# Expert layer: the second layer's bias as vector additions, expert 0's tokens stored by the first stage, 52 slots instead of 53, columns requested two groups ahead

## The chip, the cores and the metric

The kernel runs on one core of a Trainium2 chip. The metric is the device time of one execution in microseconds: the median of the timed runs. The profile is of one further execution.

## The reference, cut to what matters

A patch embedding of 16 images (196 patches each) is joined with 512 text positions, giving 708 positions of 192 numbers for each of 16 items: 11328 tokens. A state-space layer and then a mixture-of-experts layer are added to it. The change touches only the second of these:

```python
route_prob = softmax(xt @ Ws + bs)            # 9 experts
p, routes  = max(route_prob), argmax(route_prob)
h   = gelu(einsum('td,edf->tef', xt, W1) + b1)          # 192 -> 768
out = einsum('tef,efd->ted', h, W2) + b2                # 768 -> 192, b2 is the second layer's bias
common, sel = out[:, 0, :], out[routes]
final = where(routes == 0, common, p * sel + (1 - p) * common)
```

Every token goes through expert 0 ("common"), and through the one expert that its route names. A token whose route is expert 0 needs only the common one, since the reference's `scaling` is 1.

## The kernel before, in words

The kernel is written by hand for five engines, each with its own program order, and semaphores between them (`wait_ge`, `then_inc`; `at_least` is a wait that is left out where its value is zero or below). It has four stages.

1. Patch embedding, up to about 180 us, and the preparation of the weights in two half-precision parts (high and low).
2. The state-space layer with the router, up to about 757 us: 30 groups of 3 tiles of 128 tokens. It leaves each token's row (normalised row, residual, and one more column) in `ffn_rows` and the transposed columns in `n_cols`, both in DRAM.
3. The common stage, 757 to 1075 us: the same 30 groups through expert 0. In group g TensorE computes the first layer of g (three units of 20 matmuls, L1798) and the second layer of g-1 (three tiles of 18 matmuls, L1811 to L1813, and one bias matmul, L1814) in the order first(0), first(1), second(0), second(1), first(2), second(2). ScalarE applies the gelu (L1005) and rounds it to the high half (L1008), VectorE forms the low half (L1497, `low_half`) and adds the weighted result to the residual (L1506, `add_common`). SyncE loads columns (L664, L665) and rows (L677) and stores the weighted sum and the route weight back to `ffn_rows` (L682). Beside it VectorE, GpSimd and TensorE work out the routing in a few steps tied to group numbers (`route_step`): in groups 5 to 13 VectorE marks places (L1434, L1436), GpSimd multiplies the marks (L828, L830), and TensorE adds them up one group later (L1778).
4. The slot stage, 1075 us to the end: the tokens sorted by expert into slots of 256, each slot of one expert. GpSimd gathers the rows of a slot (L839) two slots ahead and scatters the results to the output (L847). TensorE computes the first layer (30 matmuls, L1847), transposes the next slot's rows (L1855), and computes the second layer of the slot before (36 matmuls, L1867 to L1869, and two bias matmuls, L1871). VectorE forms the low halves (L1537), copies the transposed tokens (L1546, L1547) and mixes (L1553). All slots are computed, whether tokens fill them or not: `SLOTS` is a constant, the most that 9 experts can need.

The bias matmul in both stages has a constant row as its stationary operand (`g_scale_row`) and the two halves of the bias in two rows of `b2h`; it runs over all 128 rows of the array. The stationary operand of the matmuls ahead of it are the token columns.

What sets the order: each engine's program order alone. SyncE's order in the common stage is, in each group g, columns of g+1, store of g-1, rows of g+1 (`common_step`). Columns and rows have two buffers each, and a load waits for its buffer's last reader. In groups 18 to 27 the engines run a loop of two groups; the other groups are written out.

## Time and profile before

| | |
|---|---|
| median of 3 runs | 1464.6 us (1459.97, 1464.6, 1465.11) |
| the profiled execution | 1463.54 us, span 1461.8 us |
| mean granted TensorE clock | 0.961 of full |
| busy: TensorE, VectorE, ScalarE, GpSimd | 90%, 69%, 60%, 51% |
| DMA | 143.52 MB, mean 98 GB/s |

The span is the time from the first to the last instruction of the profiled execution; the run's own time is 1.74 us longer. A busy share is an average over four stages, so it is to be read by stage. Matmuls are pipelined: one of them shows about 0.25 us from start to end while the next starts about 0.08 us later, so what a matmul costs is read from the distance between starts, and not from its own duration. "Idle before" in a row is the time that the engine waited ahead of the instruction, and what ended it.

### The profile page before, as it was taken

How to read it: one execution, taken by the hardware profiler on the slowest of the kernel's cores; microseconds unless marked ns; L12 is line 12 of the kernel's file. 1: busy time of each engine (PE TensorE's matmuls, PEld its weight loads, DVE VectorE, ACT ScalarE, POOL GpSimd, SP SyncE). 2: the span in 40 equal slices, each digit the busy share in tenths (PEclk: the TensorE clock that was granted, in tenths of full speed). 3: DMA queues.
4: the chain of work that ended last, by engine and by line, in shares of the span. 5: the costliest groups of instructions: out<-in, count | busy, mean ns of one | idle time of the engine just before them, and what ended most of it. 6: DMA issues, size and time to landing. Idle time of an engine off the chain costs nothing.

```text
span 1461.8 us, 34395 instructions
## 1 busy us (share of the span) xinstructions
PE 1321.7 (90%) x11551; PEld 1109.1 (76%) x11551; DVE 1004.7 (69%) x2322; ACT 875.4 (60%) x1610; POOL 749.2 (51%) x848
## 2 busy tenths in 40 slices
PE   5976899898999898999969899999979999999996
PEld 5974677677777676777747677777759999999995
DVE  3765989899999999999825777644425555555553
ACT  2313578788887777887645444545535565655653
POOL 5002577777777777777720355100025565565653
PEclk9997999999999999999969999999989999999998
DMA  8975223333333331222131222233322233223231
GB/s 204 248 193 148 71 65 96 101 103 119 101 96 119 119 105 57 78 81 73 66 116 62 89 84 87 82 100 102 93 81 78 80 88 90 80 83 92 85 89 23
DMA packets 110134, 143.52 MB, mean 98 GB/s; under 512 B 11555, under 2 KB 89230, under 8 KB 109879
## 3 DMA queue, kind: packets, MB, share of 16 engines
q1 hardware_dynamic: 96936, 109.60, 24.8%
q0 software_dynamic: 12992, 32.28, 8.1%
q8 instruction: 74, 1.21, 0.3%
q14 instruction: 52, 0.42, 0.1%
q10 hardware_dynamic: 80, 0.00, 0.0%
HBM read 95.11 MB, written 48.45 MB: 98 GB/s over the span
## 4 chain that ended last, share of the span: by engine, by line
PE 55%; DVE 20%; issue 8%; DMA 7%; ACT 5%; POOL 3%; SPq 1%; DVEq 0%; POOLq 0%; ACTq 0%
PE ps L1847 12%; PE ps L1798 7%; PE ps L1647 5%; PE ps L1867 4%; PE ps L1869 4%; PE ps L1868 4%; DVE arena L1237 3%; PE ps L1669 3%; DMA arena<-in_L_ffn_W_dram 3%; PE ps L1679 2%; PE ps L1811 2%; DMA w_all<-in_x_dram 2%; PE ps L1813 2%; PE ps L1812 2%; DVE arena L1161 2%
## 5 line engine op out<-in xcount | busy, mean ns | idle before, releaser
L1537 DVE SCALAR_TENSOR_TENSOR arena<-arena,g_scale 128x512 f16<-128x512 f32 x159 | 119.3, 750 | 135.6 <-ACT arena L1021 135.6
L839 POOL DMA_INDIRECT arena<-ffn_rows,arena x106 | 109.5, 1033 | 187.6 <-issue 187.3
L1018 ACT ACTIVATE arena<-ps,inv_h 128x512 f32<-128x512 f32 x159 | 107.3, 675 | 155.6 <-PE ps L1847 155.6
L1847 PE MATMUL ps<-arena,w_all 128*128 128x256 f16 x1590 | 186.3, 275 | 1.9 <-DVE arena L1547 1.9
L1497 DVE SCALAR_TENSOR_TENSOR arena<-arena,g_scale 128x768 f16<-128x768 f32 (+1 forms) x90 | 92.8, 1039 | 128.8 <-ACT arena L1008 128.8
L1847 PEld LDWEIGHTS ps<-arena,w_all 128*128 x1590 | 154.9, 98 | 22.8 <-issue 2.3
L847 POOL DMA_INDIRECT out_dram<-arena x106 | 107.6, 1015 | 125.2 <-DVE arena L1553 106.9
L1005 ACT ACTIVATE arena<-ps,inv_h 128x768 f32<-128x768 f32 (+1 forms) x90 | 79.9, 888 | 148.6 <-PE ps L1798 148.6
L1798 PE MATMUL ps<-arena,w_all 128*128 128x384 f16 (+1 forms) x900 | 157.5, 328 | 11.1 <-DMA arena<-n_cols 11.1
L1867 PE MATMUL ps<-w_all,arena 128*128 x636 | 156.5, 246 | 1.0 <-DVE arena L1553 1.0
L1869 PE MATMUL ps<-w_all,arena 128*128 x636 | 156.5, 246 | 0.0
L1868 PE MATMUL ps<-w_all,arena 128*128 x636 | 156.5, 246 | 0.0
L532 POOL TENSOR_TENSOR arena<-arena 128x768 f32<-128x768 f32 x60 | 130.9, 2202 | 45.5 <-DVE arena L1262 45.5
L1669 PE MATMUL ps<-arena 128*128 128x64 f32 x1080 | 136.3, 277 | 0.4 <-DVE arena L532 0.4
L1798 PEld LDWEIGHTS ps<-arena,w_all 128*128 128x128 f16 x900 | 87.1, 98 | 64.4 <-issue 10.6
L1811 PE MATMUL ps<-w_all,arena 128*128 128x192 f16 x534 | 131.3, 246 | 1.4 <-issue 0.8
L1669 PEld LDWEIGHTS ps<-arena 128*128 128x128 f32 x1080 | 131.7, 195 | 0.9 <-DVE arena L532 0.7
L1813 PE MATMUL ps<-w_all,arena 128*128 128x192 f16 x534 | 131.3, 246 | 0.0
L1812 PE MATMUL ps<-w_all,arena 128*128 128x192 f16 x534 | 131.2, 246 | 0.0
L804 POOL TENSOR_TENSOR arena<-arena,D_bc 128x384 f32<-128x384 f32 x90 | 84.5, 965 | 69.8 <-DVE arena L1247 68.5
L1021 ACT ACTIVATE arena<-arena,g_scale 128x512 f16<-128x512 f32 x159 | 114.8, 722 | 5.2
L1237 DVE SCALAR_TENSOR_TENSOR arena<-arena,ps 128x768 f32<-128x768 f32 x120 | 111.3, 944 | 4.0 <-ACT arena L903 3.8
(287 smaller groups left out, 3428.1 us busy)
## 6 DMA issues: line engine op xcount, KB each, us to landing
ffn_rows<-arena SPq DMA_DIRECT2D x30, 576.0 KB, 3.6
arena<-in_txt_dram SPq DMA_DIRECT2D x128, 96.0 KB
arena<-in_L_ffn_W_dram SPq DMA_DIRECT2D x18, 576.0 KB, 6.0
w_all<-in_x_dram SPq DMA_DIRECT2D x16, 588.0 KB
n_cols<-arena SPq DMA_DIRECT2D x30, 288.0 KB, 3.2
arena<-n_cols SPq DMA_DIRECT2D x30, 288.0 KB, 3.1
ffn_rows<-arena SPq DMA_DIRECT2D x29, 289.5 KB, 2.7
arena<-ffn_rows SPq DMA_DIRECT2D x29, 288.0 KB, 2.9
```

The lines of the kernel that those rows point to most:

```text
L532: return eng.tensor_tensor(M_all[:, k].rearrange("p h (n j) -> p h n j", j=TIMES), g, d, ALU.mult)
L1237: dve.scalar_tensor_tensor(dst, dst, 1.0, ps[0:n, b:b + 2, 0:384], ALU.add, ALU.mult).then_inc(silu_done, 1)
L1537: dve.scalar_tensor_tensor(g_lo[t.par][:, cs, :], g32[i].rearrange("p (c t) -> p c t", c=2), g_scale[:, 0:1], g_hi[t.par][:, cs, :], ALU.m ...
L1669: last = nc.tensor.matmul(ps[:, Y_BANK[k], h * HEADDIM:(h + 1) * HEADDIM], M_all[:, k, h, :], xs[prv.par][:, k, h * HEADDIM:(h + 1) * HEAD ...
L1798: last = nc.tensor.matmul(o, W[0:n, 0, c * P:(c + 1) * P], r, start=m == 0, stop=m == 4)
L1811: nc.tensor.matmul(o, hi, W2hi[:, 0, c, :], start=c == 0, stop=False)
L1812: nc.tensor.matmul(o, hi, W2lo[:, 0, c, :], start=False, stop=False)
L1813: nc.tensor.matmul(o, lo, W2hi[:, 0, c, :], start=False, stop=False)
L1847: last = nc.tensor.matmul(o, W[0:n, bass.ds(e, 1), c * P:(c + 1) * P], r, start=m == 0, stop=m == 4)
L1867: nc.tensor.matmul(o, hi, wc(W2hi, c), start=c == 0, stop=False)
L1868: nc.tensor.matmul(o, lo, wc(W2hi, c), start=False, stop=False)
L1869: nc.tensor.matmul(o, hi, wc(W2lo, c), start=False, stop=False)
```

## The change

- The bias matmuls L1814 (one for each tile of the common stage) and L1871 (two for each slot) are gone, and with them `g_scale_row` and `b2h`. The bias, scaled, lies in DRAM as one row for each expert in full precision (`b2_rows`). Expert 0's row is spread over all partitions once (`b2_common`). In the common stage VectorE adds it to the residual rows (`add_bias`, three additions of 128x192 a group), ahead of `low_half(1)`. In the slot stage SyncE reads the slot's expert, loads that expert's row spread over 128 partitions (`b2_row`, four buffers), and VectorE adds it, weighted, to the two tiles of the slot before, ahead of `low_half(2)`.
- The common stage stores each tile's sum straight to the output too (`store_out`, three DMAs a group), and tokens whose route is expert 0 get no place in a slot. So the slots hold 8 experts: 52 slots instead of 53, and the routing's tables have 8 rows for 9.
- SyncE's order in a group becomes: store of g-1, the three output stores of g-1, columns of g+2, rows of g+1. The load of rows now waits for the output stores of its buffer as well. Its groups are all written out, with no loop.
- GpSimd waits for all output stores before its first gather.

The core of the diff (lines of the same kind and renamed sizes are left out):

```diff
...
-SLOTS = (TOKENS + EXPERTS * (SLOT - 1)) // SLOT
+OWN = EXPERTS - 1
+SLOTS = (TOKENS + OWN * (SLOT - 1)) // SLOT
...
@@ SyncE, common stage @@
                 at_least(sp, st_base[group.par], 16 * group.j)
+                at_least(sp, st_out[group.par], 16 * GT * group.j)
                 sp.dma_start(rows_[:, :, 0:D], dram[:, :, D:2 * D]).then_inc(ld_rows[group.par], 16)
...
+            def store_out(group):
+
+                for k in range(tiles_of(group)):
+                    tile = group.n * GT + k
+                    n0 = tile * POS_TILE + (N_PATCH if tile < TEXT_TILES else -N_TEXT)
+                    n = POS_TILE if tile < TEXT_TILES else min(POS_TILE, N_PATCH - n0)
+                    sp.dma_start(out[:, n0:n0 + n, :].rearrange("b n d -> n b d"),
+                                 c_rows[group.par][0:n * TIMES, k, 0:D]).then_inc(st_out[group.par], 16)
+
             def common_step(group):
                 nxt, prv = group.shift(1), group.shift(-1)
-                if valid(nxt):
+                if group.n < 0:
                     load_cols(nxt)
+                    load_cols(group.shift(2))
                 if valid(prv):
                     store_base(prv)
+                    store_out(prv)
+                if group.n >= 0 and valid(group.shift(2)):
+                    load_cols(group.shift(2))
                 if valid(nxt):
                     load_c_rows(nxt)
 
-            common_pipeline(sp, common_step)
+            for n in range(-1, GROUPS + 1):
+                common_step(Group(n // 2, n % 2))
+
+            sp.wait_ge(rt_done, 1)
+            for n in range(SLOTS):
+                t = Group(n // SLOTS_AT_ONCE, n % SLOTS_AT_ONCE, SLOTS_AT_ONCE)
+                e = sp.value_load(expert_ids[0:1, n:n + 1], min_val=1, max_val=EXPERTS - 1)
+                at_least(sp, bias_added, 2 * (n - SLOTS_AT_ONCE + 1))
+                sp.dma_start(b2_row[t.r], b2_rows[bass.ds(e, 1), :].to_broadcast([P, D])).then_inc(f_bias[t.r], 16)
...
@@ GpSimd, ahead of the gathers @@
+            pool.wait_ge(st_out[0], 16 * GT * (GROUPS // 2))
+            pool.wait_ge(st_out[1], 16 * (GT * (GROUPS // 2) - 1))
...
@@ VectorE, common stage @@
+                def add_bias():
...
+                    for k in range(tiles_of(prv)):
+                        dve.scalar_tensor_tensor(c_rows[prv.par][:, k, 0:D], b2_common[:, :], c_w[prv.par][:, k:k + 1],
+                                                 c_rows[prv.par][:, k, 0:D], ALU.mult, ALU.add).then_inc(c_bias, 1)
...
                 low_half(0)
+                add_bias()
                 low_half(1)
...
@@ VectorE, slot stage, between the copies and low_half(2) @@
+                if slot_valid(prv):
+                    dve.wait_ge(f_rows[prv.r], 32 * (prv.j + 1))
+                    dve.wait_ge(f_bias[prv.r], 16 * (prv.j + 1))
+                    for k in range(2):
+                        base = tok_row[prv.r][k][:, D:2 * D]
+                        dve.scalar_tensor_tensor(base, b2_row[prv.r], tok_row[prv.r][k][:, 2 * D:ROW_W], base, ALU.mult, ALU.add).then_inc(bias_added, 1)
                 low_half(2)
...
@@ TensorE @@
-                    nc.tensor.matmul(o, g_scale_row[:, :], b2h[:, 0, :], start=False, stop=True).then_inc(c2_mm, 1)
+                    last.then_inc(c2_mm, 1)
...
-                    for k in range(2):
-                        nc.tensor.matmul(ps[:, 5 + k, 0:D], g_scale_row[:, :], b2h[:, bass.ds(ep, 1), :], start=False, stop=True).then_inc(two_mm, 1)
+                            last = nc.tensor.matmul(o, hi, wc(W2lo, c), start=False, stop=c == FCH - 1)
+                            if c == FCH - 1:
+                                last.then_inc(two_mm, 1)
```

In the rows of program order below an operation's line number is that of its own kernel; digits in names are left out (`b_rows` is `b2_rows`, `b_common` is `b2_common`, `out_dram` the output).

SyncE in the common stage, two groups of the kernel before:

```order
L682 DMA ffn_rows<-arena 128x3x193 [waits base_done]
L677 DMA arena<-ffn_rows 128x3x192 [waits st_base0]
L664 DMA arena<-n_cols 128x1152 [waits c1_mm]
L665 DMA arena<-n_cols 64x384
L682 DMA ffn_rows<-arena 128x3x193 [waits base_done]
L677 DMA arena<-ffn_rows 128x3x192 [waits st_base1]
```

The same place in the changed kernel (L689 is the store, L697 the output stores, L670 and L671 the columns, L684 the rows):

```order
L689 DMA ffn_rows<-arena 128x3x193 [waits base_done]
L697 DMA out_dram<-arena 8x16x192 x3
L670 DMA arena<-n_cols 128x1152 [waits c1_mm]
L671 DMA arena<-n_cols 64x384
L684 DMA arena<-ffn_rows 128x3x192 [waits st_out0,st_base0]
L689 DMA ffn_rows<-arena 128x3x193 [waits base_done]
```

The columns stood behind the rows, which wait for the store to land; they now stand ahead of them, behind three output stores.

VectorE in one slot of the kernel before (L1537 is the low half, L1546 and L1547 the copies, L1553 the mix):

```order
L1537 SCALAR_TENSOR_TENSOR arena<-arena,g_scale 128x512 [waits two_mm,hi_done] x2
L1546 COPY arena<-ps 128x768 [waits hid_mm,fx_mm]
L1547 COPY arena<-ps 64x256
L1537 SCALAR_TENSOR_TENSOR arena<-arena,g_scale 128x512 [waits two_mm,hi_done]
L1553 SCALAR_TENSOR_TENSOR arena<-ps,arena 128x192 [waits f_out0_0,two_mm]
L1553 SCALAR_TENSOR_TENSOR arena<-ps,arena 128x192 [waits f_out1_0,two_mm]
```

And in the changed kernel:

```order
L1576 SCALAR_TENSOR_TENSOR arena<-arena,g_scale 128x512 [waits two_mm,hi_done] x2
L1585 COPY arena<-ps 128x768 [waits hid_mm,fx_mm]
L1586 COPY arena<-ps 64x256
L1592 SCALAR_TENSOR_TENSOR arena<-arena 128x192 [waits f_bias0,f_rows0]
L1592 SCALAR_TENSOR_TENSOR arena<-arena 128x192
L1576 SCALAR_TENSOR_TENSOR arena<-arena,g_scale 128x512 [waits two_mm,hi_done]
L1599 SCALAR_TENSOR_TENSOR arena<-ps,arena 128x192 [waits f_out0_0,bias_added,two_mm]
L1599 SCALAR_TENSOR_TENSOR arena<-ps,arena 128x192 [waits f_out1_0,bias_added,two_mm]
```

Two additions (L1592) stand between the copies and the third low half; everything else keeps its place.

## Rows read from the trace of the kernel before

**Rows 1.** Stages: busy time and count by engine, granted clock, DMA share, GB/s.

```profile
...
760.00:1069.00 309.00, 294.14 (x2632) 231.61 (x2633) 180.81 (x305) 159.22 (x179) 62.32 (x18) 0.99 0.28 88
...
1100.00:1440.00 340.00, 339.56 (x3710) 320.04 (x3709) 178.77 (x350) 200.72 (x301) 203.62 (x199) 1.00 0.30 85
```

**Rows 2.** The chain that ended last, slot stage: start, us, engine and line.

```profile
...
1099.09 3.30 PE ps L1847 x30
...
1438.19 3.30 PE ps L1847 x30
```

**Rows 3.** TensorE, order of time: start, us, instruction; one second-layer tile.

```profile
...
999.85 0.25 PE L1811 MATMUL ps<-w_all,arena 128*128 128x192 f16 x1
...
1001.33 0.25 PE L1814 MATMUL ps<-b2h,g_scale_row 128*128 128x192 f16 x1
1001.41 1.79 PE L1798 MATMUL ps<-arena,w_all 128*128 128x384 f16 x10
```

**Rows 4.** The page, its groups: the first layer of the common stage.

```profile
...
L1798 PE MATMUL ps<-arena,w_all 128*128 128x384 f16 (+1 forms) x900 | 157.5, 328 | 11.1 <-DMA arena<-n_cols 11.1
```

**Rows 5.** TensorE, order of time: three of its idle times, with their releasers.

```profile
...
760.71 11.01 PE L1798 MATMUL ps<-arena,w_all 128*128 128x384 f16 x50 [4.90 <-DMA arena<-n_cols]
...
790.61 3.44 PE L1798 MATMUL ps<-arena,w_all 128*128 128x384 f16 x20 [2.02 <-DMA arena<-n_cols]
...
855.65 1.09 PE L1778 MATMUL ps<-arena 128*128 128x212 bf16 x10 [1.72 <-POOL arena L830]
```

**Rows 6.** Waits from 820 us: us in total, times, longest.

```profile
...
PE ps L1778 <- POOL arena L830: 7.4, 5, 2.4
```

**Rows 7.** SyncE, order of time: DMAs of one group.

```profile
...
1016.29 0.40 SPq L682 DMA_DIRECT2D ffn_rows<-arena  x1
1019.23 0.38 SPq L677 DMA_DIRECT2D arena<-ffn_rows  x1
1020.25 0.35 SPq L664 DMA_DIRECT2D arena<-n_cols  x1
```

**Rows 8.** SyncE, text loads: issue time in ns, min/median/max.

```profile
...
L585 SPq DMA_DIRECT2D arena<-in_txt_dram x128: 588/589/1934, 102.1 to 587.1; - x128
```

**Rows 9.** DMA issues: count, KB each, median us to landing.

```profile
...
ffn_rows<-arena SPq DMA_DIRECT2D x29, 289.5 KB, 2.7
arena<-ffn_rows SPq DMA_DIRECT2D x29, 288.0 KB, 2.9
...
h_rows<-w_all POOLq DMA_DIRECT2D x1, 144.0 KB, 8.0
```

**Rows 10.** VectorE, order of time: one group of the common stage.

```profile
...
1016.02 0.28 DVE L1516 TENSOR_SCALAR arena<-weights,neg_inv_out,inv_out 128x3 f32 x1
...
1018.22 1.02 DVE L1497 SCALAR_TENSOR_TENSOR arena<-arena,g_scale 128x768 f16<-128x768 f32 x1 [1.79 <-ACT arena L1008]
1019.87 1.02 DVE L1497 SCALAR_TENSOR_TENSOR arena<-arena,g_scale 128x768 f16<-128x768 f32 x1 [0.63 <-ACT arena L1008]
```

**Rows 11.** VectorE, groups by line: busy us, mean ns, idle before.

```profile
...
L1553 DVE SCALAR_TENSOR_TENSOR arena<-ps,arena 128x192 f32<-128x192 f32 x106 | 39.4, 413 | 40.5 <-PE ps L1871 40.5
...
L1450 DVE SCALAR_TENSOR_TENSOR arena<-arena 128x106 f32<-128x106 f32 x1 | 0.3, 270 | 0.0
```

**Rows 12.** GpSimd, order of time: the second routing step of two groups.

```profile
...
837.76 2.97 POOL L830 TENSOR_SCALAR arena<-arena 128x1060 bf16<-128x1060 bf16 x1
...
850.85 4.66 POOL L830 TENSOR_SCALAR arena<-arena 128x1060 bf16<-128x1060 bf16 x1
```

**Rows 13.** VectorE, order of time: beside the longer of these.

```profile
...
850.82 1.94 DVE L1497 SCALAR_TENSOR_TENSOR arena<-arena,g_scale 128x768 f16<-128x768 f32 x2
```

**Rows 14.** The chain, between the stages: the last store, the gather.

```profile
...
1075.03 2.04 DMA ffn_rows<-arena
1079.59 3.10 DMA arena<-ffn_rows,arena
```

**Rows 15.** VectorE, order of time: the mix of one slot.

```profile
...
1105.81 0.74 DVE L1553 SCALAR_TENSOR_TENSOR arena<-ps,arena 128x192 f32<-128x192 f32 x2 [0.71 <-PE ps L1871]
```

More of the change, by code:

```diff
@@ L299, in build_kernel @@
         row_p1 = rt.take(1)
-        seg0, count, before, total_e, tiles_e, tile_end, slot0 = [rt.take(EXPERTS) for _ in range(7)]
-        slot, is_pad = [rt.take(TILES) for _ in range(2)]
+        seg0, count, before, total_e, tiles_e, tile_end, slot0 = [rt.take(OWN) for _ in range(7)]
+        slot, is_pad, is_common = [rt.take(TILES) for _ in range(3)]
         slot_q, slot_i = [rt.take(TILES // 2).bitcast(bf16) for _ in range(2)]
@@ L1768, in count_experts @@
                 pe.wait_ge(rt_g, 6)
-                nc.tensor.matmul(ps[:, 6, 0:EXPERTS], earlier_rows[:, :], count, start=True, stop=True)
-                nc.tensor.matmul(ps[:, 6, 16:16 + EXPERTS], ones[:, :], count, start=True, stop=True).then_inc(rt_count, 1)
+                nc.tensor.matmul(ps[:, 6, 0:OWN], earlier_rows[:, :], count, start=True, stop=True)
+                nc.tensor.matmul(ps[:, 6, 16:16 + OWN], ones[:, :], count, start=True, stop=True).then_inc(rt_count, 1)
             def add_tiles(j):
```

80 lines of the change are left out of this document (44 added, 36 removed).

## The prediction, made before the changed kernel had run

> **What bounds the kernel now.** I read the windows by stage first, since busy shares over the whole span mix four stages, then the chain, then who ends TensorE's idle time. In the slot stage TensorE is busy 339.56 of 340.00 us at a granted clock of 1.00 of full (the 2.4 GHz level) [rows 1]: nothing else ends a slot. The chain runs on it alone there: from the first layer of slot 2 (1099.09) to that of slot 52 (1438.19) are 50 slots, 339.10 / 50 = 6.78 us each [rows 2]. In the common stage TensorE is busy 294.14 of 309.00 us [rows 1]. Of its idle time 11.1 us end with columns from DRAM [rows 4], of which 4.90 us are the very first load [rows 5] and 6.2 us come later, and 7.4 us in 5 waits end with GpSimd's multiplication in the routing [rows 6]. Between the stages TensorE waits for a chain of last store, gather, first transposes [rows 14]. The two stages before are left alone: there only VectorE loses a fill of `b2h` and a few small preparations, which I cost at nothing.
>
> **The bias matmuls.** Starts tell the cost: from the first L1811 of a tile (999.85) to the next unit (1001.41) 19 matmuls pass [rows 3], 1.56 / 19 = 0.082 us each, the bias matmul L1814 among them. A slot has two: 52 x 2 x 0.082 = 8.5 us, all on the path, as TensorE has no idle time there. The common stage has 89: 7.3 us. I take this only for the groups outside the routing's chain (below), 62 of 89, so 5.1 us.
>
> **One slot fewer.** 6.78 us [rows 2], whole: the slots are computed whether filled or not, and the last ones pass at the same pace as the others. Slots together: 8.5 + 6.8 = 15.3 us less. Expert 0's tokens are no longer gathered and scattered, but GpSimd's DMAs are not what a slot waits for, so that is worth nothing in time.
>
> **Additions in the slots.** The trace has no addition of 128x192 with everything in SBUF. Nearest: the mix of the same width from PSUM, 413 ns, and the same operation from SBUF on 106 columns, 270 ns [rows 11]. These are the bounds; I take 0.33 us, as the width adds to the narrow one. Two a slot are 0.66 us. VectorE is busy 178.77 of 340 us [rows 1], and ahead of the mix it idles 0.71 us [rows 15]: the additions stand just before the low half ahead of the mix, so they fill that hole. TensorE needs the third low half and the mix only a slot later. Their cover is TensorE's own 6.6 us; cost nothing, and at the upper bound 0.83 - 0.71 = 0.12 us of a later mix, still covered. The bias row is requested when the slot four before it is done with its buffer, some 20 us ahead; no transfer of the trace comes near that (8.0 us is the longest I hold against it [rows 9]).
>
> **Additions in the common stage.** Three a group, 1.0 us (0.8 to 1.2), between the first and second low half. VectorE idles 1.79 us ahead of the first and 0.63 us ahead of the second low half [rows 10]; the second comes some 0.4 us later, the third waits for ScalarE anyway. VectorE's 180.81 us [rows 1] become 211 of about 300. Cost nothing outside the routing.
>
> **The routing's chain.** In nine groups VectorE marks, GpSimd multiplies twice, TensorE adds up one group later, and every second time TensorE waits for GpSimd (1.72 us in [rows 5]; 7.4 us in 5 waits [rows 6]). A matmul taken out of a group that ends in such a wait gives its time to the wait. And the multiplication itself is stretched by VectorE: 2.97 us alone, 4.66 us [rows 12] with two low halves of 1.94 us beside it [rows 13], so 1.69 us, 0.85 for each. The three additions will fall between these two low halves, 1.0 us more of the same kind (two operands from SBUF); in that proportion the multiplication grows by 0.8 us. Five such cycles: +4.0 us. Against it go the three bias matmuls that lie inside each cycle's chain, 5 x 3 x 0.082 = 1.2 us, and shorter marks (104 columns for 106, 2% of some 8 us on the chain, five times: 0.8 us). Net +2.0 us; bounds -2.2 (the 27 matmuls gained in full, no stretch) and +6.
>
> Rows 12 and 13 show that the two engines hinder each other in part. The Trainium skill, page "SBUF — State Buffer", section "Who interferes with whom", says that a VectorE instruction with two SBUF inputs contends with a GpSimd instruction that reads SBUF, and that whichever comes second blocks fully. By that rule an addition that comes second would stand until the multiplication's end; the trace does not bear that out for the low halves, which took 0.97 us each beside it. The sum would be as in the second rival below.
>
> **Columns two groups ahead.** In SyncE's queue the columns came behind the rows, and those behind the landing of the store: 1016.29, 1019.23, 1020.25 [rows 7]. Now they come behind the store (0.40) and three output stores. A text load has the output store's access pattern and takes 0.59 us to issue [rows 8]: 1016.29 + 0.40 + 1.77 = 1018.46. In the groups where the waits are (written out, columns right behind the rows at about +3.3 us) this is 1.1 us earlier. It is the same point of the pipeline, so the "two groups" buy 1.1 us and no more. Three of the later waits (2.02 us in [rows 5] is the longest) lose 1.1 us each: 3.3 us less; bounds 0 (the stores' 288 KB ahead in the queue eat it) and 6.2.
>
> **Rows behind the output stores.** The row load now waits for the output stores too: last one issued about 1018.5, landing 2.7 us later as the base store does [rows 9], 1021.2; rows there 2.9 us on [rows 9], 1024.1. VectorE asks for them one group after 1016.02 [rows 10], at 309 / 30 = 10.3 us a group at 1026.3: 2.2 us spare, and 1.79 us of idle time behind [rows 10]. Cost nothing.
>
> **Between the stages.** The last sum starts a chain of store (1075.03, 2.04 us) and gather [rows 14]. The gather now waits for two output stores issued behind that store: 0.40 + 2 x 0.59 = 1.6 us later than the store's own issue, and landing like it; GpSimd took some time from landing to start, which stays. I take +1.3 us, bounds 0.3 and 4.
>
> **Sum.** -15.3 - 5.1 + 2.0 - 3.3 + 1.3 = -20.4 us, on the profiled execution's 1463.54 us: 1443.1. That execution lies 1.1 us under the median shown; I forecast 1443.5 us.
>
> **Rivals.** First: the common stage gives nothing. VectorE's additions cost there what the matmuls free, in the early routing groups too, where it works through wide tables: -15.3 + 1.3 = -14.0, 1449.5 us. For it: the columns' waits follow VectorE's late sums. Against: VectorE idles 40% of that stage. Chance 0.17.
>
> Second: full blocking. In each of the nine routing groups an addition stands until the multiplication ends, up to 3 us, and VectorE's next low half behind it: -20.4 - 2.0 + 9 x 2 = -4.4, 1459 us (the page's rule above). Against it: the low halves passed. Chance 0.03.
>
> Third: more than forecast. The columns' waits vanish and the routing is not stretched: -15.3 - 7.3 - 6.2 + 0.6 = -28.2, 1435.5 us. Chance 0.10.
>
> Fourth, slower than before: the output stores land late, and the row load behind them. With the spare time above, a landing past 2.7 + 2.2 + 1.8 = 6.7 us puts the excess into each of 30 groups. The one write to DRAM that took so long landed in 8.0 us [rows 9], from another queue in the crowded start; that would be 1.3 x 30 = 39 us: -20.4 + 39, some 1482 us. It decides for slower from 7.4 us on. Against it: stores of three times the size land in 2.7 us. Chance 0.03.
>
> Fifth: the change does less than it says in the queue. The output stores' packets (768 B each) delay columns by half a microsecond in the 20 ordinary groups: +10 us, 1453.5 us. Chance 0.07.
>
> **How the numbers follow.** The forecast has 0.60 with a range of its own from 1439 to 1448. With the first and third rival that is 0.87; the range 1435 to 1450 holds some 0.82. The measurement can tell about 0.5%, 7.3 us. Faster by more than that (under 1457.3): 0.93; within: 0.04; slower: 0.03.
>
> **What would show it.** Right: a slot period of 6.61 us in the chain, 52 slots; TensorE still busy all of the slot stage; ordinary common groups shorter by 0.25 us; the multiplication at 5.3 us or so where it was 4.66; the first gather about 1.3 us further from VectorE's last sum than before; column waits after the first down from 6.2 to about 3 us. Wrong: VectorE waiting for rows or bias rows, TensorE waiting for a low half, an addition of several microseconds beside a GpSimd instruction, or a slot period above 6.65 us.

## The result, and the profile after

The changed kernel takes 1453.57 us (median of 5 runs, 1451.33 to 1454.35), the kernel before in the same comparison 1465.11 us (1459.97 to 1465.46). The ratio is 0.9917, with a 95% interval of 0.9904 to 0.9931: faster by 0.8%, some 12 us. The forecast was 1443.5 us in a range of 1435 to 1450, so the direction was right and the size was not: of about 20 us that were to go, 12 went. The profiled execution took 1451.33 us with a span of 1449.6 us; that of before had a span of 1461.8 us and the same mean granted clock, 0.961. The difference of 12.2 us between the two spans can be laid out stage by stage, from starts in the two traces:

| stretch | before, us | after, us | difference | forecast |
|---|---|---|---|---|
| start to the first layer of the common stage | 760.71 | 759.36 | -1.4 | 0 |
| from there to the issue of the last base store | 314.3 | 303.7 | -10.6 | -6.4 |
| last base store to the first layer of slot 0 | 9.5 | 13.4 | +3.9 | +1.3 |
| first layer of slot 0 to that of slot 51 | 346.9 | 350.2 | +3.4 | -8.3 |
| the 53rd slot | 6.8 | none | -6.8 | -6.8 |
| last slot to the end | 23.6 | 22.9 | -0.7 | 0 |

The fourth line is the one to explain. TensorE lost two matmuls in each of these slots, 8.3 us in all, and the stretch became longer. The difference to the forecast, 11.7 us, is more than the whole miss; the common stage gave back some of it. The first two lines are to be read with care, as one trace differs from the next: in the traces of the experiments below, whose first stages are the same or nearly so, the first layer begins at 759.1 to 764.5 us, and where the common stage is the same too, the second stretch lasts 303.4 to 307.5 us.

The page of after, whose parts answer to [rows 4] and to the busy shares read first:

```profile
PE 1302.1 (90%) x11284; PEld 1084.9 (75%) x11284; DVE 1061.6 (73%) x2507; ACT 871.2 (60%) x1604; POOL 777.7 (54%) x844
...
L869 POOL DMA_INDIRECT arena<-ffn_rows,arena x104 | 141.1, 1357 | 183.7 <-DMA out_dram<-arena 152.2
...
L1844 PE MATMUL ps<-arena,w_all 128*128 128x384 f16 (+1 forms) x900 | 156.2, 326 | 9.0 <-DMA arena<-n_cols 9.0
```

The columns' waits went from 11.1 us to 9.0 us. The gather group is the costliest of GpSimd, and its mean of 1357 ns (before: 1033 ns) will turn out to be the key: neither its opcode nor its bytes were changed.

The windows of after, in the columns of [rows 1] (busy and count of TensorE, its weight loads, VectorE, ScalarE, GpSimd, then granted clock, DMA share, GB/s):

```profile
760.00:1069.00 309.00, 289.58 (x2595) 227.67 (x2593) 213.31 (x401) 160.44 (x180) 62.10 (x19) 0.99 0.40 118
...
1095.00:1395.00 300.00, 291.87 (x3142) 269.43 (x3140) 182.32 (x394) 173.69 (x261) 210.84 (x175) 1.00 0.39 99
```

In [rows 1] TensorE was busy 339.56 of 340.00 us of the slot stage. Now it idles 8.1 of 300 us at the same clock of 1.00, and its weight loads, 94% busy before, are at 90%. What it waits for stands in the waits of after, from 1060 us to the end (us in total, times, longest):

```profile
PE ps L1901 <- DMA arena<-ffn_rows,arena: 20.3, 15, 12.2
PEld ps L1901 <- DMA arena<-ffn_rows,arena: 15.4, 24, 1.9
```

One of the 15 waits, of 12.2 us, is the boundary between the stages; 14 more and the weight loads' 24 lie in the slots. The transposes of a slot's tokens wait for the gather of these tokens. The chain of after shows the same, where before it ran on TensorE alone [rows 2]:

```profile
1069.11 5.47 DMA arena<-ffn_rows,arena
1076.44 3.94 PE ps L1893 x20
...
1102.07 5.03 DMA arena<-ffn_rows,arena
...
1135.80 6.05 DMA arena<-ffn_rows,arena
```

A gather that needed 3.10 us in [rows 14] stands here with 5 to 6 us. GpSimd in order of time, with the start, us and idle time before (after; L877 is the scatter, L869 the gather):

```profile
1094.10 1.05 POOL L869 DMA_INDIRECT arena<-ffn_rows,arena  x1 [0.30 <-issue]
1095.46 2.31 POOL L869 DMA_INDIRECT arena<-ffn_rows,arena  x1 [0.31 <-issue]
1098.08 1.02 POOL L877 DMA_INDIRECT out_dram<-arena  x1 [0.30 <-issue]
...
1102.07 2.31 POOL L869 DMA_INDIRECT arena<-ffn_rows,arena  x1 [0.31 <-issue]
...
1108.99 2.24 POOL L869 DMA_INDIRECT arena<-ffn_rows,arena  x1 [0.31 <-issue]
...
1115.64 1.01 POOL L869 DMA_INDIRECT arena<-ffn_rows,arena  x1 [0.31 <-issue]
```

And VectorE beside it (L1592 the additions, L1576 the low half, L1599 the mix):

```profile
1095.49 0.73 DVE L1592 SCALAR_TENSOR_TENSOR arena<-arena 128x192 f32<-128x192 f32 x2
1096.15 0.73 DVE L1576 SCALAR_TENSOR_TENSOR arena<-arena,g_scale 128x512 f16<-128x512 f32 x1
...
1102.09 0.73 DVE L1592 SCALAR_TENSOR_TENSOR arena<-arena 128x192 f32<-128x192 f32 x2
...
1108.95 0.73 DVE L1592 SCALAR_TENSOR_TENSOR arena<-arena 128x192 f32<-128x192 f32 x2
...
1115.90 0.73 DVE L1592 SCALAR_TENSOR_TENSOR arena<-arena 128x192 f32<-128x192 f32 x2
```

The additions themselves take 0.33 us each, as forecast (the records overlap: the next instruction starts 0.66 us after the two). But the second gather of a slot, which starts within a tenth of a microsecond of them (1095.46 beside 1095.49, 1102.07 beside 1102.09, 1108.99 beside 1108.95), takes 2.24 to 2.31 us in these rows. In the whole trace 25 second gathers start between 0.08 us ahead of the additions and 0.04 us behind them, and take 2.24 to 2.37 us; one more, and one first gather, start later in VectorE's run and take 1.54 and 1.72 us. The one at 1115.64 started 0.26 us ahead of the additions at 1115.90 and took 1.01 us, as did all second gathers that started 0.15 us ahead or more (1.01 to 1.02 us). The excess of the group is 141.1 - 107.2 us (the second number is that of the first experiment) = 33.9 us, and these 27 of the 104 gathers make it up. With one held gather GpSimd's turn of two gathers and two scatters is 4 x (1.02 + 0.31) + 1.3 = 6.6 us, as long as TensorE's own slot: the spare time that GpSimd had in a slot before, 6.77 - 4 x 1.33 = 1.45 us, is gone, and each gather lands later. Not every slot pays: about half pass in 6.60 to 6.62 us, and the excess stands in the others, up to 8.39 us. That the phases shift until the gather falls ahead of the additions, and then meet again, is a reading of these starts.

### The profile page after: what moved, and what is told of

Same layout as the page of the kernel before. It is cut to its first block, busy times and chain, and to the rows that moved or that the text cites. A ratio compares the mean times of both kernels' runs of the same rounds, so it can differ in the third digit from the quotient of the medians.

```text
span 1449.6 us, 34351 instructions
## 1 busy us (share of the span) xinstructions
PE 1302.1 (90%) x11284; PEld 1084.9 (75%) x11284; DVE 1061.6 (73%) x2507; ACT 871.2 (60%) x1604; POOL 777.7 (54%) x844
## 4 chain that ended last, share of the span: by engine, by line
PE 38%; DVE 21%; issue 13%; DMA 10%; POOL 8%; ACT 7%; SPq 2%; DVEq 0%; POOLq 0%; ACTq 0%
PE ps L1844 7%; DMA arena<-ffn_rows,arena 5%; PE ps L1693 5%; DVE arena L1266 3%; PE ps L1715 3%; POOL arena L869 3%; PE ps L1725 3%; POOL out_dram L877 2%; PE ps L1893 2%; PE ps L1857 2%; PE ps L1859 2%; PE ps L1858 2%; DMA w_all<-in_x_dram 2%; DMA arena<-in_L_ffn_W_dram 2%; DVE arena L1190 2%
## 5 line engine op out<-in xcount | busy, mean ns | idle before, releaser
L869 POOL DMA_INDIRECT arena<-ffn_rows,arena x104 | 141.1, 1357 | 183.7 <-DMA out_dram<-arena 152.2
L1576 DVE SCALAR_TENSOR_TENSOR arena<-arena,g_scale 128x512 f16<-128x512 f32 x156 | 116.6, 748 | 135.4 <-ACT arena L1051 135.4
L1893 PE MATMUL ps<-arena,w_all 128*128 128x256 f16 x1560 | 181.5, 274 | 2.6 <-DVE arena L1586 2.6
L1893 PEld LDWEIGHTS ps<-arena,w_all 128*128 x1560 | 151.4, 98 | 22.5 <-issue 3.0
L877 POOL DMA_INDIRECT out_dram<-arena x104 | 105.5, 1015 | 94.5 <-DVE arena L1599 69.3
L1913 PE MATMUL ps<-w_all,arena 128*128 x624 | 153.5, 246 | 0.8 <-DVE arena L1599 0.8
L1915 PE MATMUL ps<-w_all,arena 128*128 x624 | 153.5, 246 | 0.0
L1914 PE MATMUL ps<-w_all,arena 128*128 x624 | 153.5, 246 | 0.0
```

Of the source, the lines that this page charges most:

```text
L869: pool.indirect_dma_start(tok_row[t.r][k], None, ffn_rows, bass.IndirectOffsetOnAxis(ap=row_ids[:, i:i + 1], axis=0), bounds_check=ROWS - ...
L877: pool.indirect_dma_start(out_rows, bass.IndirectOffsetOnAxis(ap=out_ids[:, i:i + 1], axis=0), mixed[t.par][k], None, bounds_check=TOKENS ...
L1893: last = nc.tensor.matmul(o, W[0:n, bass.ds(e, 1), c * P:(c + 1) * P], r, start=m == 0, stop=m == 4)
L1913: nc.tensor.matmul(o, hi, wc(W2hi, c), start=c == 0, stop=False)
L1914: nc.tensor.matmul(o, lo, wc(W2hi, c), start=False, stop=False)
L1915: last = nc.tensor.matmul(o, hi, wc(W2lo, c), start=False, stop=c == FCH - 1)
```

## The experiments

Each edit is against the changed kernel unless it says otherwise. "Slots" below is the time from the first first-layer matmul of slot 0 to the last one of the last slot's first layer (353.3 us after, over 52 slots; 356.7 us before, over 53); "gather" the mean of a gather. Kernels of a batch share their runs of the kernel before: 1466.69 us for the first four, 1466.09 us for the next four, 1464.63 us for the last four.

### Neither additions nor row loads in the slots

```diff
 VectorE, slot stage
-                if slot_valid(prv):
-                    dve.wait_ge(f_rows[prv.r], 32 * (prv.j + 1))
-                    dve.wait_ge(f_bias[prv.r], 16 * (prv.j + 1))
-                    for k in range(2):
-                        base = tok_row[prv.r][k][:, D:2 * D]
-                        dve.scalar_tensor_tensor(base, b2_row[prv.r], ...)
 SyncE
-            for n in range(SLOTS):
...
-                sp.dma_start(b2_row[t.r], b2_rows[bass.ds(e, 1), :].to_broadcast([P, D])).then_inc(f_bias[t.r], 16)
```

This leaves the second layer's bias of experts 1 to 8 out.

> The changed kernel without the slot stage's bias rows: no additions on VectorE and no row loads by SyncE there (that part of the bias is left out of the result). The changed kernel has 350.2 us from the first layer of slot 0 to that of slot 51 (51 periods, 6.87 us each) where TensorE's own work is 6.61 us, so 337 us. Theory S (the additions stretch one gather of a slot on GpSimd from 1.02 to 2.3 us, GpSimd is then full and rows come late) and theory L (the bias row loads, issued while the gathers' rows move, delay their landing) both expect 337 us here and a time some 13 us below the changed kernel's 1453.6, about 1440; a kernel that stays above 1448 would say that neither is the cause (one slot fewer and other tokens in the slots would be left). L also expects the first slot 8.8 us after the first gather to come back to about 6.5 us.

Measured: 1441.49 us, ratio 0.9844 (0.9812 to 0.9875). Slots 342.3 us, so 11.0 us less than after. The gather is back at 1031 ns:

```profile
L864 POOL DMA_INDIRECT arena<-ffn_rows,arena x104 | 107.2, 1031 | 183.6 <-DMA out_dram<-arena 152.1 <-issue 31.2 <-DVE arena L1587 0.3
```

Slot 0 starts 6.5 us after the first gather (after: 8.8 us). What was missing is in the additions and the row loads: without them the time is 2 us below the forecast, with the 52 slots, the store order and the common additions all in place.

### The additions alone, and the loads alone

Additions without loads: the rows of `b2_common` stand in for those of the slot's expert, which makes the bias of experts 1 to 8 a wrong one.

```diff
-                    dve.wait_ge(f_bias[prv.r], 16 * (prv.j + 1))
...
-                        dve.scalar_tensor_tensor(base, b2_row[prv.r], ...)
+                        dve.scalar_tensor_tensor(base, b2_common[:, :], ...)
```

> The slot additions stay, but take expert 0's row, already in SBUF, for every slot (the wrong expert's bias in the result), so SyncE's 52 row loads are gone. Theory S: the gathers stay stretched (mean above 1.3 us), slot 0 to 51 stays near 348 to 350 us, and about 1451 us (only the start of the stage gains 2 us). Theory L: gathers land in 3.2 us again, TensorE has no idle time, 337 us, about 1440.

Measured: 1451.48 us, ratio 0.9895 (0.9865 to 0.9926). Slots 349.9 us, and the gather is long without a single row load:

```profile
L864 POOL DMA_INDIRECT arena<-ffn_rows,arena x104 | 149.6, 1438 | 183.9 <-DMA out_dram<-arena 152.4 <-issue 31.5
```

Loads without additions (VectorE still waits for each row, and a load waits for the mixes of the slot four before instead of its additions; the bias of experts 1 to 8 is left out):

> The 52 bias row loads stay and VectorE still waits for them, but the additions are left out (no bias of the slots in the result). Theory S: no gather stretched (mean 1.02 to 1.04 us), slots at 6.61 us, 337 us, about 1442 (the late start of the stage stays). Theory L: landing stays at 3.5 us or more, slots near 6.87 us, about 1452.

Measured: 1445.12 us, ratio 0.9851 (0.9821 to 0.9881). Slots 342.8 us, gather:

```profile
L869 POOL DMA_INDIRECT arena<-ffn_rows,arena x104 | 107.4, 1032 | 183.9 <-DMA out_dram<-arena 152.5 <-issue 31.2 <-DVE arena L1594 0.3
```

Slot 0 starts 8.8 us after the first gather. So the two parts have two effects: additions stretch the gathers and cost 7.6 us over the slots (349.9 - 342.3); loads cost nothing there (0.5 us), but 2.3 us at the boundary. Together the slots are at 353.3 us, 3 us more than both effects added up; a held gather that also shares the queues with a row load lands later still. That last reason is argued and was not measured apart.

### The additions at the start of VectorE's slot step

```diff
             def slot_step(t):
                 nxt, prv = t.shift(1), t.shift(-1)
...
+                if slot_valid(prv):
...
                 low_half(0)
                 low_half(1)
...
-                if slot_valid(prv):
...
                 low_half(2)
```

The two waits and the two additions move together. The same operations, the same waits and the whole result, another place in VectorE's order.

> The whole result is computed; the two slot additions stand at the start of VectorE's slot step, ahead of the first low half, where VectorE idles 1.9 us and GpSimd is in the scatters, instead of right behind the copies where they meet the second gather. Theory S, if it is the meeting with the gather's first part that stretches it: gathers back to 1.03 us, slots near 6.61 us, about 1441. If any meeting with GpSimd's DMA instructions stretches them, the scatters grow instead (above 1.1 us in the mean) and the time stays near 1452. Theory L: no change, 1453.

Measured: 1445.39 us, ratio 0.9863 (0.9836 to 0.9891). Slots 343.5 us, gather 1032 ns. GpSimd and VectorE in order of time there (L1584 is the additions):

```profile
1105.84 1.01 POOL L869 DMA_INDIRECT arena<-ffn_rows,arena  x1 [0.31 <-issue]
...
1107.84 0.74 DVE L1584 SCALAR_TENSOR_TENSOR arena<-arena 128x192 f32<-128x192 f32 x2
```

The additions now run after the mix, 2.0 us from the second gather's start, and no gather is held. The windows over the same 300 us:

```profile
1095.00:1395.00 300.00, 298.20 (x3249) 280.40 (x3247) 191.16 (x407) 180.49 (x271) 185.84 (x181) 1.00 0.38 102
```

TensorE is busy 298.20 us where it was 291.87 us, though VectorE does as much as before. The cost was thus not VectorE's time, nor the loads, but the place of the additions beside a gather. 9.8 us of the slots came back by moving six lines.

### The additions behind the third low half

```diff
-                if slot_valid(prv):
...
                 low_half(2)
+                if slot_valid(prv):
...
```

> The whole result; of the changed kernel only the place of the two slot additions differs: behind the third low half, ahead of the mix. Second gathers that begin within 0.1 us of the first addition took 2.3 us, those that begin 0.15 us or more ahead of it 1.01 us, and in the kernel before a gather that begins 0.07 us ahead of a low half takes 1.02 us. If only the additions' kind (both inputs full precision in SBUF) holds a gather in its first tenth of a microsecond, gathers are back to 1.03 us, 337 to 340 us for slots 0 to 51, about 1442 to 1445. If the additions hold it at whatever point they meet it, they stay above 1.2 us in the mean and the time at 1450 or more.

Measured: 1446.34 us, ratio 0.9849 (0.9812 to 0.9885). Slots 344.4 us, gather 1043 ns. Here too the second gather has nearly always started before the additions do. It was enough that the low half stands between: the additions begin some 0.7 us later. One gather came 0.32 us ahead of them, in the middle of the low half, and took 1.95 us.

### One addition instead of two

```diff
                     for k in range(2):
+                        if k == 1:
+                            continue
```

(with the semaphore counted up by 2). The bias of a slot's second tile is left out. If the gather is held for VectorE's unbroken run of work behind the first addition, a held gather should be shorter by one addition, 0.33 us.

> One slot addition instead of two, at the changed kernel's place (half of the slot bias is left out). A held gather ended 2.28 us after the first addition began, which is the end of two additions (0.33 each) and the low half (0.67) and 0.93 us of its own. If it is held to the end of that unbroken run of operations, a held gather now takes 2.0 us (1.00 + 0.95); if it were held by the additions alone, 1.3 us, and before by 1.6 us.

Measured in a single run: 1447.44 us, slots 344.4 us, gather 1064 ns. A held one:

```profile
1113.70 1.92 POOL L869 DMA_INDIRECT arena<-ffn_rows,arena  x1 [0.31 <-issue]
```

and VectorE beside it (L1594 is the addition):

```profile
1113.65 0.40 DVE L1594 SCALAR_TENSOR_TENSOR arena<-arena 128x192 f32<-128x192 f32 x1
1113.98 0.74 DVE L1576 SCALAR_TENSOR_TENSOR arena<-arena,g_scale 128x512 f16<-128x512 f32 x1
```

Three gathers that start 0.04 to 0.05 us behind the addition take 1.91 to 1.92 us, where those with that start took 2.24 to 2.25 us beside two additions. The end of the one shown follows from the starts: the run of VectorE work ends at about 1113.65 + 0.33 + 0.67 = 1114.65, and the gather ends at 1115.62, 0.97 us later, about the time that a free one takes alone. So it does not progress slowly; it stands until the run is over. Besides these three only two later starts were held in this kernel (1.39 and 1.17 us), and the slots lost little.

A low half without an addition beside it can do this too, but only to a later start. In the kernel before a gather starts 0.02 us ahead of one in each slot, and takes its usual time; GpSimd's row and then VectorE's:

```profile
1104.34 1.02 POOL L839 DMA_INDIRECT arena<-ffn_rows,arena  x1 [0.30 <-issue]
...
1104.36 0.74 DVE L1537 SCALAR_TENSOR_TENSOR arena<-arena,g_scale 128x512 f16<-128x512 f32 x1
```

The same trace has a scatter that starts 0.31 us behind a low half, and it takes 1.31 us where its group has 1015 ns:

```profile
1279.05 0.75 DVE L1537 SCALAR_TENSOR_TENSOR arena<-arena,g_scale 128x512 f16<-128x512 f32 x1 [0.58 <-ACT arena L1021]
...
1279.36 1.31 POOL L847 DMA_INDIRECT out_dram<-arena  x1 [2.01 <-issue]
```

It ends at 1280.67, 0.95 us behind the end of the low half (1279.05 + 0.67). The other traces agree: gathers and scatters that start up to 0.09 us behind such a low half take 1.00 to 1.05 us, scatters that start 0.13 to 0.33 us behind it 1.50 down to 1.30 us, and two gathers that start 0.52 and 0.55 us behind it 1.11 and 1.13 us. So the additions seem to change the start from which a gather is held: 0.08 us ahead of them already, just where the second gather stood. Both operations have two operands from SBUF; why their windows differ was not tried. Nor is it the additions alone: with the additions first in the step, a gather that started 0.19 us behind two additions with no low half behind them took 1.10 us.

The Trainium skill, page "SBUF — State Buffer", section "Who interferes with whom", says that a VectorE instruction with two SBUF inputs contends with a GpSimd instruction that reads SBUF. The same page's section "Summary: rules for kernel authors" says that of such a pair the second one to issue blocks fully until the first finishes. The held gathers agree with the contention, with 2.31 us for 1.02 us. Which of the two comes second does not decide it here: gathers that started up to 0.08 us ahead of the additions were the ones held, and where a low half starts 0.02 us behind a gather neither is (0.74 us and 1.02 us).

### The bias row of the first slot requested later

On top of the additions at the start of the step:

```diff
             for n in range(SLOTS):
                 t = Group(n // SLOTS_AT_ONCE, n % SLOTS_AT_ONCE, SLOTS_AT_ONCE)
+                if n == 0:
+                    sp.wait_ge(f_rows[1], 32)
                 e = sp.value_load(expert_ids[0:1, n:n + 1], min_val=1, max_val=EXPERTS - 1)
```

SyncE requests no bias row until the tokens of slot 1 have landed.

> The whole result: the kernel with the slot additions at the start of VectorE's slot step, and SyncE's first bias row load held back until the rows of slot 1 have landed. Theory: the four first row loads, issued with the first gathers, delay the first slot by 2.3 us (first gather to first layer of slot 0 took 8.8 and 8.9 us in the kernels with the loads, 6.5 us in the two without). Expect 6.5 us there and some 2 us less than the 1445.4 of the kernel without this wait, about 1443. Rival: the delay comes from the output stores still landing, and stays at 8.8 us.

Measured: 1441.71 us, ratio 0.9823 (0.9789 to 0.9857). Slots 343.2 us, and slot 0 starts 6.6 us after the first gather (8.9 us without this line). So the other 2.3 us of the boundary are the first four bias rows. They leave SyncE's queue just as the first gather starts, as SyncE and GpSimd of after show in order of time:

```profile
1063.04 0.37 SPq L689 DMA_DIRECT2D ffn_rows<-arena  x1
...
1066.01 30.72 SPq L721 DMA_DIRECT2D arena<-b_rows  x6
```

```profile
1067.61 1.20 POOL L869 DMA_INDIRECT arena<-ffn_rows,arena  x1 [152.21 <-DMA out_dram<-arena]
```

Each is 96 KB and is needed only a slot later. This kernel computes the whole result and lies 12 us below the change under study, with intervals that do not touch (0.9789 to 0.9857, against 0.9904 to 0.9931).

### The slot's bias as matmuls again

52 slots, common additions and stores as changed, but `g_scale_row`, `b2h` and two matmuls per slot are back, and no row loads or additions are in the slots.

```diff
+                    for k in range(2):
+                        nc.tensor.matmul(ps[:, 5 + k, 0:D], g_scale_row[:, :], b2h[:, bass.ds(ep, 1), :], start=False, stop=True).then_inc(two_mm, 1)
...
-                if slot_valid(prv):
...
```

> The whole result: the changed kernel with the bias of the slots as two matmuls a slot again (high and low half, as in the kernel before), no slot additions and no row loads; the common stage with vector additions and output stores, and 52 slots, stay. TensorE's own work is then 6.77 us a slot: 51 x 6.77 = 345.3 us from slot 0 to slot 51, against 350.2 in the changed kernel and 337 without bias. Gathers 1.03 us. Expect 1440 (without bias) + 8.5 = 1449 us, some 4 us below the changed kernel: in the slots the additions, as placed, cost more than the matmuls they replace. Rival: no bias matmul is worth 8.5 us if something else ends a slot, then 1441.

Measured: 1447.93 us, ratio 0.9878 (0.9836 to 0.992). Slots 351.9 us, gather 1034 ns; TensorE is busy nearly as it was in [rows 1]:

```profile
1095.00:1395.00 300.00, 298.49 (x3252) 279.68 (x3251) 157.26 (x308) 176.19 (x264) 181.69 (x176) 1.00 0.30 85
```

Against it the slots with well-placed additions take 343.2 to 343.5 us: 8.4 to 8.7 us less, which is what the forecast had put on the removed matmuls (8.5 us). The pace says the same: most slots here pass in 6.77 us, as in the kernel before, and with the additions out of the way in 6.60 to 6.61 us. That term was right, only the additions' place had eaten it. Where they were put by the change, the slots take 353.3 us, so in that place they are worse than the matmuls by 1.4 us. The slots with matmuls took some 3 us more than was expected of them. The weight loads of the transposes waited 3.4 us, in 7 slots, for gathered rows (0.7 us once in the kernel before), though no gather was held; why these rows landed later is open.

### Columns behind the rows again

On top of the late first row (1441.71 us), as are the next two:

```diff
-                if group.n >= 0 and valid(group.shift(2)):
-                    load_cols(group.shift(2))
                 if valid(nxt):
                     load_c_rows(nxt)
+                if group.n >= 0 and valid(group.shift(2)):
+                    load_cols(group.shift(2))
```

> The whole result. Base of these four is the kernel with the slot additions first and the first row load late (1441.7). Here the columns stand behind the rows again in SyncE's order, and the rows wait for the output stores' landing. If the columns' place was worth something, TensorE waits for columns in ordinary groups: they are requested some 2.5 us later than in the base (the output stores' landing), where they have 2 us to spare, so about 0.5 us in each of 20 groups: 1450 to 1455. Rival: the place is worth 1 us or less a few times, and the time stays within 1441 to 1445.

Measured: 1472.13 us, ratio 1.0046 (1.0032 to 1.006), 30 us slower than with the columns in front, and far beyond either expectation. The waits of the common stage (9.4 us in 5 waits in the kernel that it builds on):

```profile
PE ps L1846 <- DMA arena<-n_cols: 31.0, 15, 4.9
```

SyncE in order of time, one group:

```profile
1017.06 1.93 SPq L697 DMA_DIRECT2D out_dram<-arena  x3
1021.24 0.36 SPq L684 DMA_DIRECT2D arena<-ffn_rows  x1
1021.65 0.48 SPq L670 DMA_DIRECT2D arena<-n_cols  x1
```

The base store of this group was issued at 1016.65. The row load stands until the output stores have landed, 4.6 us behind the base store where it was 2.9 us in [rows 7], and the columns stand behind it, 5.0 us for 4.0 us. The order of the columns was costed in the forecast as 1.1 us less in each of three waits. Its greater part is that it takes the columns out of the shadow of the new stores: without it the whole, even with the slots mended, is slower than the kernel before. The column waits explain some 22 of the 30 us; the granted clock from 930 to 1060 us was also lower, 0.97 for 1.00, and the rest was not laid out.

### The common stage without its output stores

```diff
                     store_base(prv)
-                    store_out(prv)
```

(and the waits for them). The output of every token not in a slot is left out.

> The base without the 89 output stores and all waits for them (expert 0's tokens are then missing in the output). Theory: they cost 1.5 us ahead of the first gather and about 1.5 us in later column requests at the groups that the routing makes late: 1438.5. If their packets hold up the columns and rows in every group: 1432 or less. If the kernel's own spread hides all: 1441.

Measured: 1436.07 us, ratio 0.9806 (0.979 to 0.9822), 5.6 us below the same kernel with its stores. Of the waits for columns only the first load is left:

```profile
PE ps L1842 <- DMA arena<-n_cols: 4.9, 1, 4.9
```

So the later column waits, 4.1 us in after and 4.5 us in the kernel that this one builds on, belong to the 89 output stores ahead of them. They issue in 0.64 us each where the forecast took 0.59 us.

### The common stage without its additions

Expert 0's bias is left out: `add_bias()` and the wait for it are gone.

> The base without the common stage's additions on VectorE (expert 0's second bias is left out of the result). The prediction had them cost 4 us through GpSimd's multiplications and nothing elsewhere; the changed kernel's multiplications took 2.92 to 4.02 us and the additions beside them 0.6 us each instead of 0.33, so VectorE was held, not GpSimd. Theory now: the additions cost nothing that ends a group: 1440 to 1442. The prediction's theory: 1437.5.

Measured: 1448.12 us, ratio 0.9875 (0.9857 to 0.9893), 6 us slower than with the additions. Waits for the routing, and the windows over a part of it:

```profile
PE ps L1826 <- POOL arena L860: 10.5, 5, 3.0
...
860.00:930.00 70.00, 64.33 (x559) 51.64 (x558) 46.09 (x61) 32.40 (x36) 38.49 (x12) 0.95 0.37 107
```

The same of after:

```profile
PE ps L1824 <- POOL arena L858: 6.7, 6, 2.4
...
860.00:930.00 70.00, 66.94 (x604) 52.84 (x602) 58.32 (x87) 35.10 (x39) 34.62 (x10) 1.00 0.39 111
```

Taking work from VectorE made TensorE wait longer for GpSimd: without the additions the two low halves fall together, and every second multiplication takes 4.62 us beside them, where the kernel that this one builds on has 4.02 us and after 2.92 to 4.03 us. The granted clock was also lower in this stretch, 0.95 for 1.00. From 830 to 930 us it was 0.93 here, and 0.98 to 1.00 in the traces with the additions and this order of stores; there the time from the first layer to the first gather is 308 to 312 us, here 319 us. So a part of the 6 us may be the clock. And 1.8 us of the difference between the two profiled executions lie in one slot, the 30th (10.51 us for 8.75 us). How much is the clock's was not settled; that taking the common additions out gains nothing is.

### The first gather ahead of the output stores

On top of the late first row, the token buffers lie where no common row does, and GpSimd waits for the output stores only before its first scatter.

```diff
-            pool.wait_ge(st_out[0], 16 * GT * (GROUPS // 2))
-            pool.wait_ge(st_out[1], 16 * (GT * (GROUPS // 2) - 1))
...
+                if t.n == 0:
+                    pool.wait_ge(st_out[0], 16 * GT * (GROUPS // 2))
+                    pool.wait_ge(st_out[1], 16 * (GT * (GROUPS // 2) - 1))
                 for k in range(2):
                     i = 2 * t.n + k
                     pool.wait_ge(mix_done, i + 1)
```

> The whole result: the base with the gathered rows in other SBUF columns than the rows that are still being stored, so that the first gather waits only for the base stores, and the output stores are waited for ahead of the first scatter. Last base store to first gather took 4.6 us (3.0 in the kernel before). Expect 3.0 again and 1.5 us less, about 1440. Rival: the gathers then meet the output stores' packets and land later by as much.

Measured: 1441.01 us, ratio 0.9839 (0.9821 to 0.9856). GpSimd, the first gather, and what ended its wait:

```profile
1069.13 1.20 POOL L870 DMA_INDIRECT arena<-ffn_rows,arena  x1 [150.93 <-DMA ffn_rows<-arena]
```

It is now released by the base store, 3.2 us after that store's issue at 1065.89, where after had 1067.61 - 1063.04 = 4.6 us. That 1.3 us is what the forecast had for this wait. Against the kernel that it builds on the median is 0.7 us lower and the intervals overlap; the gain shows in the trace alone.

## Why the prediction was right or wrong

- **The bias matmuls of the slots (-8.5 us)**: right. Slots with matmuls 351.9 us, with additions out of the gathers' way 343.2 to 343.5 us; the usual slot went from 6.77 to 6.60 or 6.61 us, as forecast.
- **One slot fewer (-6.8 us)**: right, 1438.19 - 1431.42 = 6.77 us in the trace of before, and all of it is gone.
- **Additions in the slots cost nothing**: the step that failed. Their duration was right (0.33 us), and so was the hole in VectorE's time. The forecast looked for whom VectorE keeps waiting: TensorE's next slot, the mix. It did not look at GpSimd, which runs its second gather just there: [rows 15] and the start of that gather in the same trace (1104.34 beside the low half at 1104.36) would have shown the overlap. It had even weighed such an interference, but only for the multiplication of the routing, and had called the gathers worth nothing in time, as "GpSimd's DMAs are not what a slot waits for". At a slot of 6.61 us they have 6.61 - 4 x 1.33 = 1.3 us to spare, and a hold of 1.3 us takes all of it. Cost: the slots at 353.3 us instead of 343.2 us, 10 us. Against the forecast it is 11.7 us over 51 slots; the 1.6 us between is left even with the additions moved, and it stands in the first slot and the 30th (7.5 to 8.8 us in those traces), which were long before too (7.60 and 7.38 us). The mean period was 350.23 / 51 = 6.87 us where 6.61 us were forecast. A period above 6.65 us was named as a sign of being wrong, and it was one.
- **Between the stages (+1.3 us)**: mis-sized, +3.9 us. The wait for the output stores took 1.5 us (3.05 us before from store to gather, 4.57 us after), as forecast. Missing were four bias rows of 96 KB in front of the first gathers, 2.4 us (6.47 us before from gather to slot, 8.83 us after), and gone with one line of delay. The forecast had checked that the bias row is there in time, not whom its transfer pushes back.
- **The routing's chain (+2.0 us)**: missed with the sign. The multiplication was to grow from 4.66 to 5.3 us or more; it took 2.92 to 4.03 us, and all nine together 33.0 us where they took 34.1 us, of which 2% go with the narrower marks. The forecast read 2.97 us as the multiplication alone, but in [rows 12] a low half of 1.02 us (838.94) runs inside it, so such an overlap need not stretch it. Additions between the low halves pulled these apart, and were themselves held: three took 1.86 us at 846.97 beside the multiplication, 1.06 us where they ran free. TensorE's waits for the second step went from 7.4 to 6.7 us (6.4 to 7.5 us in the experiments with this common stage), so they did not take up what the matmuls gave, and all 89 matmuls count: 7.3 us, not 5.1 us.
- **Columns (-3.3 us)**: near, -2.1 us (11.1 to 9.0 us), within its bounds.
- **Common stage as a whole**: -7.3 - 2.1 - 0.7 = -10.1 us by these rows, and -10.6 us measured, with the few microseconds between one trace and the next that are named above. An ordinary group takes 9.36 us, 0.25 us less than the 9.60 us of before, as forecast. The chain of after, first layers of two groups:

```profile
1022.72 3.26 PE ps L1844 x20
1032.08 3.27 PE ps L1844 x20
```

- **Rows behind the output stores cost nothing**: right for TensorE, not for VectorE. VectorE waited for rows three times, 2.4 us in all (1.54 us the longest, at 788.99; none before), which the forecast had named as a sign of being wrong. No wait of TensorE follows from the longest: VectorE's next work waited 0.86 us for ScalarE.
- **Of the rivals** the median lay on the time of the fifth (1453.5 us), but by another mechanism: the output stores cost 4 to 5 us of column waits, not 10 us, and the columns still came out ahead. The second, full blocking, came nearest in kind, but in another place and the other way round: it had VectorE stand for GpSimd's multiplication, and what stood was GpSimd's gather, for VectorE. In the routing it is worth less than nothing; beside the gathers it is the 10 us.

Open: why a gather is held from an earlier start by the additions than by a low half, and what the low half behind the additions has to do with it; why the slots with matmuls took 3 us more than expected; and what share of the difference without common additions is the clock's.

## What to carry to other kernels

An operation that is put into an engine's idle time is free for that engine only: read also which instruction of GpSimd starts there, and what spare time it has in a turn. When a loop gets slower by more than the added work, compare the mean of every unchanged instruction first; here one group went from 1.03 to 1.36 us, and moving two additions gave back 10 us. And where a new transfer is ready early, ask what it stands in front of: four early bias rows cost 2.3 us, and columns left behind the new stores would have cost 30 us.

## What the runs showed of the hardware

- An indirect gather on GpSimd that starts between 0.08 us ahead of two VectorE additions with 32-bit operands from SBUF and 0.04 us behind them, with a low half behind the additions, stands until VectorE's unbroken run is over: 2.24 to 2.37 us, with one addition 1.91 to 1.92 us, free 1.02 us. Those that start 0.15 us ahead or more pass in 1.01 to 1.02 us.
- A low half without additions holds a scatter too, if it starts 0.13 to 0.33 us behind it (1.50 down to 1.30 us); with a start up to 0.09 us behind it gathers and scatters take 1.00 to 1.05 us.
- With additions between two low halves, a GpSimd multiplication that overlaps them took 4.04 us at most, without them 4.62 us. Now and then it is VectorE that is held: three additions took 1.86 us for 1.06 us.
- Four row loads of 96 KB issued 1.6 us ahead of a gather put the first transposes back by 2.3 us.
